# A four-layer attention stack on one core: scores computed in both orientations, two heads to a key tile, keys read back from memory

**Trace summary.** The page is one execution under the profiler, slowest core; times in us unless marked ns, Lnnn a source line. Parts: engine busy times, 40 slices in busy tenths (PEclk is TensorE's granted clock), DMA queues, the critical chain, the costliest instruction groups (busy, mean ns, idle before and its releaser), DMA issues.

```text
span 486.9 us, 10644 instructions
## 1 busy us (share of the span) xinstructions
PE 441.7 (91%) x3650; PEld 302.1 (62%) x3650; DVE 343.4 (71%) x962; ACT 308.9 (63%) x839; POOL 77.9 (16%) x86
## 2 busy tenths in 40 slices
PE   1869899998999898998999989999899999999995
PEld 0446566764776576666766666676566666656663
DVE  0265877778988976579665898888766677567671
ACT  1223777758786868687777766775557645556651
POOL 0105500003700270101801009110001100000000
PEclk9997999999999999999999999999999999999999
DMA  8900000000000000000000000000000000000000
GB/s 280 380 1 2 1 2 2 1 2 1 1 2 1 3 2 1 1 1 2 1 2 1 1 1 2 1 2 2 1 1 1 2 2 0 1 1 3 1 12 11
DMA packets 2292, 8.97 MB, mean 18 GB/s; under 512 B 320, under 2 KB 1472, under 8 KB 1984
## 3 DMA queue, kind: packets, MB, share of 16 engines
q1 hardware_dynamic: 2240, 8.30, 4.6%
HBM read 8.04 MB, written 0.26 MB: 17 GB/s over the span
## 4 chain that ended last, share of the span: by engine, by line
PE 68%; DVE 11%; issue 9%; ACT 8%; DMA 1%; POOL 1%; SPq 0%; DVEq 0%; ACTq 0%
PE ps_t L507 16%; PE ps_o L527 13%; PE ps_s L499 9%; PE ps_s L488 7%; DVE neg_max L650 4%; PE ps_o L534 3%; ACT probs L815 3%; PE ps_g L560 2%; PE ps_p L603 2%; ACT probs_t L824 2%; PE ps_p L613 2%; PE ps_g L564 2%; PE ps_g L572 1%; PE ps_g L553 1%; PE ps_g L580 1%
## 5 line engine op out<-in xcount | busy, mean ns | idle before, releaser
L507 PEld LDWEIGHTS ps_t<-w_sb,probs 128*128 128x128 f32 x912 | 107.8, 141 | 62.2 <-ACT probs L815 28.5
L507 PE MATMUL ps_t<-w_sb,probs 128*128 128x128 f32 x912 | 140.6, 276 | 4.5 <-ACT probs_t L824 2.8
L815 ACT ACTIVATE probs<-biased,neg_max 128x256 f32<-128x256 f32 (+1 forms) x128 | 78.6, 614 | 79.6 <-DVE neg_max L662 79.2
L815 ACT ACTIVATE probs<-ps_s,neg_max 128x512 f32<-128x512 f32 x132 | 90.9, 689 | 59.6 <-DVE neg_max L650 58.2
L650 DVE TENSOR_REDUCE neg_max<-ps_s 128x1 f32<-128x512 f32 x132 | 89.1, 684 | 34.5 <-PE ps_s L499 34.3
L670 DVE COPY probs_t<-ps_t 128x512 f32<-128x512 f32 (+1 forms) x130 | 80.3, 618 | 0.6 <-issue 0.4
L917 POOL TENSOR_SCALAR q_split_heads<-q_all,col_sb 128x256 fp32r<-128x256 f32 x56 | 51.0, 932 | 148.1 <-DVE q_split_heads L741 148.1
L527 PE MATMUL ps_o<-probs_t,vals 128*8 128x128 f32 (+2 forms) x1312 | 67.2, 276 | 2.4 <-DVE attn_high L690 0.8
L824 ACT COPY probs_t<-ps_t 128x512 f32<-128x512 f32 (+1 forms) x130 | 67.3, 518 | 2.8 <-PE ps_t L507 2.8
L662 DVE CUSTOM_DVE_ANT_0 biased<-ps_s,neg_mask 128x512 f32<-128x512 f32 x64 | 43.8, 686 | 31.1 <-PE ps_s L488 31.1
L527 PEld LDWEIGHTS ps_o<-probs_t,vals 128*8 128x8 f32 (+2 forms) x1312 | 50.6, 111 | 15.8 <-issue 14.6
(11 more groups left out here) (118 smaller groups left out, 556.0 us busy)
## 6 DMA issues: line engine op xcount, KB each, us to landing
w_sb<-rest_w SPq DMA_DIRECT2D x1, 4096.0 KB, 18.0
vals<-early_w SPq DMA_DIRECT2D x1, 1344.0 KB, 8.8
ctx_sb<-ctx_t SPq DMA_DIRECT2D x1, 512.0 KB, 4.4
bv_sb<-bv_row SPq DMA_DIRECT2D x1, 512.0 KB, 18.5
w_sb<-first_w SPq DMA_DIRECT2D x1, 384.0 KB, 3.1
x<-x_t SPq DMA_DIRECT2D x1, 256.0 KB, 3.3
vals<-dist SPq DMA_DIRECT2D x1, 256.0 KB, 9.8
attn<-mask SPq DMA_DIRECT2D x1, 256.0 KB, 10.1
```

The source lines that it names most:

```text
L507: mm = pe.transpose(ps_t[:, u.n % 2, c * P:(c + 1) * P], probs[:, u.n % 3, c * P:(c + 1) * P], w("ident"))
L815: act.activation(probs[:, u.n % 3, 0:s.keys], src, ACT.Exp, bias=neg_max[:, u.n % 8:u.n % 8 + 1], scale=-1.0 if s.bias else 1.0, accum_out ...
```

**Old kernel.**

| what | before |
|---|---|
| median of 3 runs | 490.06 us |
| the profiled execution's own time | 489.04 us |
| its span in the trace | 486.9 us |
| TensorE matmul busy | 441.7 us (91%), 3650 instructions |
| VectorE busy | 343.4 us (71%), 962 |
| ScalarE busy | 308.9 us (63%), 839 |
| GpSimd busy | 77.9 us (16%), 86 |
| chain that ended last | PE 68%, DVE 11%, issue 9%, ACT 8% |

**Reference program.**

```python
x = L0(x, ctx, ctx)       # 1 head of 128: softmax(q k^T) v + x
x = L1(x, ctx)            # self attention, 16 heads of 8, 256 keys, bias -slope*|i-j|   ("s")
                          # + LN, cross attention, 16 heads of 8, 512 keys               ("x")
                          # + LN, gated feed-forward of 512, LN
x = L2(x, ctx)            # LN, cross attention, 16 heads of 8, 512 keys, MLP of 512     ("2")
x = L3(x, ctx, ctx, mask) # 16 heads of 64, 512 keys, mask, projection, LN               ("3")
# one head:
attn = softmax(q @ k.T * scale + bias); out = attn @ v
```

**Change tried.** In stages 0, s, x and 2 the scores are computed twice. The first product, queries on partitions, serves only the row maximum, on VectorE. The maximum is split into a high and a low part, both are turned by TensorE for a group of four heads at once, and copied as two rows into the tile of queries, against two rows of ones in the tile of keys. The second product has keys on partitions and gives scores less their maximum; its exponential goes straight into the value product. There is no turn of probabilities, and the sums come out of the value product through columns of ones. Two heads share a key tile: rows 0 to 63 or 64 to 127 hold a tile's keys, and the queries of a head are placed in its 32 rows of a zeroed tile by DMA. The keys of x and 2 are computed once for all heads, split, written to memory and read back into the one tile per batch, `k_tiles`; those of s are moved into it by DMA. Glue steps are placed by their dependencies, and the last glue chain of one batch comes before the next. In stage 3 the units stay as they were; reciprocals and values are grouped in fours and its turned copies change buffers. Value biases are folded into the output biases.

```diff
-                pe.matmul(ps_s[:, u.n % 2, 0:s.keys], q, k[:, s.b * s.keys:(s.b + 1) * s.keys],
-                          start=True, stop=True).then_inc(scores_ready, 1)
...
-                for c in range(u.slot.chunks):
-                    mm = pe.transpose(ps_t[:, u.n % 2, c * P:(c + 1) * P], probs[:, u.n % 3, c * P:(c + 1) * P],
-                                      w("ident"))
...
-                dve.tensor_copy(probs_t[:, u.n % RING, 0:n], ps_t[:, u.n % 2, 0:n]).then_inc(copied["DVE"], 1)
...
-                act.activation(probs[:, u.n % 3, 0:s.keys], src, ACT.Exp, bias=neg_max[:, u.n % 8:u.n % 8 + 1],
-                               scale=-1.0 if s.bias else 1.0,
-                               accum_out=row_sum[:, u.n % 8:u.n % 8 + 1]).then_inc(exp_ready, 1)
...
+            def row(r):
...
+                    pe.matmul(to[:, 0:s.keys], q_tiles[:, s.b, r.hp, g.g, r.j, q], k_tiles[:, s.b, r.hp, g.g, 0:s.keys],
+                              start=True, stop=True).then_inc(row_full, 1)
...
+            def turned_maxima(item):
...
+                for qt in range(2):
+                    for j in range(heads):
+                        mm = pe.transpose(to[:, j * SQ + qt * P:j * SQ + (qt + 1) * P], maxima[:, 2 * qt + j, :], w("ident"))
...
+            def turned_scores(item):
+                g, hp, cc = item.args
+                s = g.slot
+                pe.wait_ge(turn_free, g.shift.m + 1)
...
+                        pe.matmul(banks[c], ident_b[:, :], dist_b[:, c, :].unsqueeze(1).to_broadcast([P, 2, SQ]),
+                                  start=True, stop=False)
...
+                        mm = pe.matmul(banks[c], k_tiles[:, s.b, hp, g.g, key:key + P],
+                                       q_tiles[:, s.b, hp, g.g, :, :].rearrange("p j q -> p (j q)"),
+                                       start=s.layer != "s", stop=True)
...
+            def value_products(v):
...
+                    for c in range(2):
+                        for i in range(4):
...
+                            mm = pe.matmul(o[32 * i:32 * (i + 1), high * SQ:(high + 1) * SQ],
+                                           v_head(s.layer, s.b * s.chunks + chunk, high * 4 + i, low),
+                                           p[:, c, i % 2, :], start=(g.g == 0 and chunk == 0), stop=final,
+                                           tile_position=(0, 32 * i))
...
+                    dve.tensor_reduce(to, src[:, 0:SK], AX.X, ALU.max, negate=True).then_inc(row_free, 1)
...
+            def split(g, r):
...
+                dve.tensor_copy(high.bitcast(F32R), src).then_inc(split_done, 1)
+                dve.wait_ge(split_done, 2 * g.n + 1)
+                dve.tensor_tensor(low.bitcast(F32R), src, high, ALU.subtract).then_inc(split_done, 1)
...
+                        ins = act.activation(to.rearrange("p c j q -> p (c j q)"), flat, ACT.Exp)
...
+                if name == "k_in":
...
+                        sp.dma_start(k_tiles[rows, b, hp, :, :].bitcast(F32),
+                                     k_dram[layer][rows, :, b * SK:(b + 1) * SK]).then_inc(k_back[b], 16)
...
+                elif name == "q_move":
...
+                    for i in range(4):
+                        rows, gs = slice(32 * i, 32 * (i + 1)), slice(2 * r, 2 * (r + 1))
+                        sp.dma_start(q_tiles[rows, b, i // 2, gs, i % 2, :].bitcast(F32),
+                                     queries[rows, gs, :]).then_inc(q_moved[b][r], 16)
```

The new table of ticks places a step one tick after what it needs, a group's rows after its queries' move, and every glue chain after the one before (`last_glue`):

```diff
+def at(step, tick):
+    step.tick = max([tick] + [s.tick + (0 if s.eng == step.eng == "PE" else 1) for s in step.after])
...
+def glue(slot, tick, last):
+
+    b, layer = slot.b, slot.layer
+    first = [last] + last_glue
...
+        if (_s.layer, _s.b, _g) in QREADY:
+            _cur = max(_cur, QREADY[_s.layer, _s.b, _g].tick + MOVE_TICKS)
```

More of the change, by code:

```diff
@@ L121 @@
[L121 to L149, removed]
@@ L196 @@
[L196 to L212, removed]
@@ L213 @@
[L213 to L242, removed]
@@ L245, in ctx_norm @@
[L245 to L259, removed]
@@ L262, in keys3_steps @@
-def keys3_steps(chunks):
-    return [step for c in chunks for half in range(B)
-            for step in (("PE", "keys3", c, half), ("ACT", "keys3_bias", c, half))]
-def values3_steps():
-    return [step for half in range(2) for c in range(NC // P)
-            for step in (("PE", "values3", c, half), ("DVE", "values3_bias", c, half))]
-def load(t):
-    pv = tick(t - PV_LAG)
-    products = {"centre": 1, "variance": 1, "fc": 8}
-    glue = sum(products.get(step[1], 4) for _, step, _ in GLUE_AT[t] if step[0] == "PE")
-    return glue + (1 if pv and pv.n in GROUP_OF_END else 0)
@@ L313, with __init__ @@
-LAST_X = max(u.n for u in UNITS if u.slot.layer == "x")
-def program(nc, first_w, rest_w, early_w, cols, bv_rows, bv3_row, x_t, ctx_t, dist, mask, out):
+        self.groups = []
+class Group:
+    def __init__(self, slot, g, n):
+        self.slot, self.g, self.n = slot, g, n
+        self.t_items = []
+class Row:
+    def __init__(self, group, hp, qt, j):
+        self.group, self.hp, self.qt, self.j = group, hp, qt, j
+        self.head = 2 * hp + j
+class Turned:
+    def __init__(self, kind, *args):
+        self.kind, self.args = kind, args
@@ new lines, with __init__ @@
+class Values:
+    def __init__(self, group, part, items):
+        self.group, self.part, self.items = group, part, items
+class Step:
+    def __init__(self, eng, name, *args, after=(), pv=None, turned=None, b=0):
+        self.keys_moved = False
+        self.eng, self.name, self.args, self.b = eng, name, args, b
+        self.after, self.pv, self.turned = list(after), pv, turned
+ROW_AT, TURN_AT, PV_AT, STEPS = {}, {}, {}, []
+MOVED = [0, 0]
+def at(step, tick):
+    step.tick = max([tick] + [s.tick + (0 if s.eng == step.eng == "PE" else 1) for s in step.after])
+    STEPS.append(step)
+    step.moved, step.keys_moved = list(MOVED), "k_move" in {s.name for s in STEPS}
+    return step
@@ new lines, with chain, norm @@
+SLOTS = [Slot(layer, b) for layer in "0sx23" for b in range(B)]
+SLOT = {(s.layer, s.b): s for s in SLOTS}
+GROUPS, ready = [], {("0", 0): 1, ("0", 1): 1}
+last_glue, last_o, last_pair = [], [], []
+QREADY, OFREE = {}, {}
+def chain(b, tick, first, steps):
+    out = list(first)
+    for s in steps:
+        s.b = b
+        s.after += out
+        out = [at(s, tick)]
+    return out
+def norm(b, tick, first, g, e, dst):
+    return chain(b, tick, first, [
+        Step("PE", "centre"), Step("ACT", "square"), Step("PE", "variance"), Step("ACT", "log"),
+        Step("ACT", "rstd"), Step("DVE", "scale", g, dst), Step("DVE", "shift", e, dst)])
@@ new lines, in q_stacks @@
+def q_stacks(b, tick, first, w, src, bias, layer):
+    before, splits, moves = list(first), [], []
+    for r in range(2):
+        pe = at(Step("PE", "q_stacks", w, src, r, after=before, b=b), tick)
+        scale = at(Step("DVE", "q_scale", bias, r, after=[pe], b=b), tick)
+        low = at(Step("ACT", "q_lo", r, after=[scale], b=b), tick)
+        split = at(Step("DVE", "q_split", r, after=[low], b=b), tick)
+        before = [scale]
+        splits.append(split)
+        moves.append(Step("SP", "q_move", r, layer, after=[split], b=b))
+        for g in (2 * r, 2 * r + 1):
+            QREADY[layer, b, g] = moves[r]
+    for move in moves:
+        at(move, tick)
+    MOVED[b] += 1
+    return [splits[1]]
@@ new lines, with __init__, last_layer @@
+VSREADY, KSREADY, FC0 = {}, {}, {}
+MOVE_TICKS, K_OUT_TICKS = 4, 2
+class Unit:
+    def __init__(self, n, row):
+        self.n, self.row, self.b, self.h, self.qt = n, row, row.group.slot.b, 4 * row.group.g + row.head, row.qt
+UNITS3, UNIT_AT, VALUES3, PROBS3 = [], {}, {}, []
+def last_layer(s, cur, last):
+    for p in range(PAIRS):
+        group = s.groups[p // 2]
+        ready_q = QREADY["3", s.b, p // 2]
+        i = s.b * PAIRS + p
+        cur = max(cur, ready_q.tick + 1)
+        if i >= 2:
+            cur = max(cur, VALUES3[i - 2][1].tick - TURN_LAG)
+        for qt in range(2):
+            for j in range(2):
+                row = Row(group, p % 2, qt, j)
+                ROW_AT[cur] = row
+                UNITS3.append(Unit(len(UNITS3), row))
+                row.unit = UNIT_AT[cur] = UNITS3[-1]
+                cur += 1
+            t = cur - 1 + TURN_LAG
+            while t in TURN_AT:
+                t += 1
+            item = TURN_AT[t] = Turned("probs3", UNITS3[-2])
+            item.tick, item.k = t, len(PROBS3)
+            PROBS3.append(item)
+        first_at = cur - 1
+        before = [VALUES3[i - 2][1]] if i >= 2 else []
+        rec = at(Step("DVE", "recips", i, after=before, b=s.b), max(first_at + 3, max(PV_AT) + 1))
+        val = at(Step("PE", "values3", i, after=[rec] + last, b=s.b), PROBS3[-1].tick + 2)
+        back = [VALUES3[i - 2][2]] if i >= 2 else []
+        turn = at(Step("ACT", "recip_turned", i, after=[val] + back, b=s.b), 0)
+        norm3 = at(Step("DVE", "normalise3", i, after=[turn], b=s.b), 0)
```

(149 more changed lines are left out.)

1298 lines of the change are left out of this document (701 added, 597 removed).

**After the run.** Slower: a run takes 2.4% more time than it did.

The changed kernel takes 502.0 us (median of 4 runs, 498.6 to 506.2) where the one before takes 489.5 us: a ratio of 1.024, with a 95% interval of 1.016 to 1.032. It is slower; whether by more than 2% is open, as the interval holds 1.02. The profiled execution took 498.58 us, its span is 496.8 us.

The account below looks back on a forecast made before the run. TensorE, with VectorE close behind, was taken to bound the kernel. 490 less 312 for the three middle layers, plus 186 for their new units, 33 glue and 10 start gave 407, stated as 405 us, range 378 to 434.

Parts of the forecast that it names:

- That the turns and copies go: Layers s, x and 2: four turns per unit (0.6 us each unit), probability copies, accumulator reads and reciprocal turns are removed.
- the 1.1 us a unit: Layers x and 2: two score products plus values, or maximum plus glue, take 1.1 us for each of 128 units.
- The start: Before layer s: grows by 10 us, as layer s now needs split and moved queries and keys first.
- Layer s: Its 64 units were estimated at 0.7 us each.
- The glue: Serial list through both batches: some 50 ticks without rows, at about 0.65 us each, add 33 us.
- The last layer: Its 256 units take 128 us; it keeps its turns and its TensorE bound, with no change in time.
- The rival named in the prediction: Between layer 0 and last layer: roughly 243 ticks still cost 1.3 us each, giving 504 us; slower had 0.02.

**Why the prediction was wrong.**

405 us was forecast, a gain of 85, and the kernel took 502.0 against 489.5. The main cause is that the new order makes TensorE wait more, on chains of steps that wait for each other, while its work fell much less than the sum assumed. TensorE's idle time in the span rose by 33.4 us (45.2 to 78.6) and its busy time fell by 23.5 (441.7 to 418.2): together the 9.9 us by which the span grew. The waits are those of the start and of layer s, 49.2 of the 78.6 us; from layer x on TensorE is busy 322.5 of 352.0 us. The 656 turns that went were some 101 us of its work, but the second score products (57.2 us), the distance products that go with them in layer s (10.5) and the turns of the maxima (16.2) came in. The busy time alone is more than the 405. About 18 us of the 418.2 are the lower clock (an estimate: half of the busy time spent at it, from windows of 1 us), so at full clock the work is some 400 us. Either way the forecast left next to nothing for waits. VectorE (busy 76 us less) and ScalarE (53 less) are busy no more than 73% of any stage. By stage:

- **That the turns and copies go: right.** 656 of 912 turns went, and layer 2 fell from 118.2 to 85.1 us. With the 64 rows of x at 71 us, the 1.1 us a unit that the sum took for x and 2 holds.
- **The start, forecast +10 us: +30.1.** This term missed by 20 us. Splitting and moving both queries and keys was seen; that in-order queues would put batch 1's values, context products and DMA issues in between was not. ScalarE's queue alone was held from 41.0 to 46.7 us by issues that write keys to memory. Moving them to another queue gave about 5 us in all.
- **Layer s, forecast 0.7 us a unit or 45 us: 78.6.** This is the worst term, 34 us. No working was given for the 0.7, and TensorE's busy time alone is 56.8 us there. A group of 8 rows takes 7.3 us from maximum to copy to product to exponential and back, 0.91 us a row with VectorE needed for 0.50; eight groups are 58 us, and the other 20 us are mostly the layer's first 25 us, with moves, a wait of 5.6 us for ScalarE's queue and a lower clock. With one of a group's two copies of maxima given to VectorE a group of s took 6.7 us, the rows of x 67.7 us in place of 71.3 and the kernel 5 to 6 us less, with TensorE's work unchanged: the chain inside a group counts. But layer s as a whole stayed at 78.5 us, so there it isn't the only limit. The 48 copies of two rows (28.2 us of ScalarE) weren't in the sum at all.
- **The glue, forecast 33 us without rows: 51.** The mechanism was right in part (a serial list longer than the other batch's rows), the size wasn't. In layer x no row of scores runs for 38.9 us, and for some 12 us in layer 2. Layer x therefore takes 110.2 us, as it did before (109.5): its whole gain is in that hole. A tick without rows was priced at 0.65 us. But TensorE is busy for 31.4 of the 38.9 us, 15.3 of them with projections for the last layer, which the term left out. With these cut to a few columns the hole shrank by 8 us. Without two norms (14 steps) it is 21.1 us; 7.5 us of projections left it in that run too, so a step was worth about 1 us (an estimate), more than the 0.65.
- **The last layer, forecast unchanged: +18.4.** Its own code hardly changed, its neighbours did. Every second pair of half-height score products no longer overlaps (1.90 us in place of 1.13; busy 47.8 us against 36.8), and it now holds four value projections, 7.9 us of busy time. With those cut to 64 columns the stage took 4.1 us less. How the rest divides, and whether the pairs cost their 11 us, wasn't tried. The Trainium skill ("TensorE: Matmul & The Clock Gate", section "The mechanism" of Part 3) says that products in different row groups of the array run together; the pairs at 1.13 us agree; in those of 1.90 us the second product waited for its bank to be read and didn't run beside the first.

The rival named in the prediction, ticks that still cost about 1.3 us because each waits for a hop, at 504 us, is near what came, in part by luck. From the first row of s to the last layer 273.9 us for 243 ticks are 1.13 us each, not 1.3, which is 42 us less than its 316; the start (+30 us, it had 10) and the last layer (+18, it had nothing) made up most of the difference. It also laid the ticks to waits alone, and from layer x on TensorE is busy 92% of the time. Slower had been given a chance of 2%.

How much is work and how much is chain differs by stage. With the second score product of x and 2 issued twice, between half and two thirds of the added 27.0 us was paid (14.6 us in those layers, 17.6 us in the whole), and with 30 us of projections left out 17.6 us came back. Without two norms, which are 14 steps a batch and little of TensorE's time, 13 us came back. So both lie on the path, and no run divides the 502.0 us between them.

The clock adds to the loss, by how much is open. TensorE was granted its lower level (1.2 GHz) for about 57 us of the span, worked out from the mean clock as 2 x (1 - 0.943) x 496.8, above all between 40 and 100 us, after it had waited up to 8.3 us at a time; before it was 8 us. What that costs depends on where it falls. In the start of the profiled execution it fell between 45 and 57 us, in waits: with idle products put into the waits the start ran at full clock, and its end didn't move (66.11 against 66.18 us). In the profiled execution without the two norms, whose start has the same code, it fell at 21 to 33 us, on products that others wait for: the same value products took 3.78 us in place of 1.99, the stretch 12.1 us in place of 7.8, and the first row of s came 4.2 us later. Of some 10.2 us at the lower level there (2 x (1 - 0.58) x 12.1) 4.3 us were lost. In 33 executions of seven kernels after the change, a hundredth less of mean clock within one kernel goes with 3.3 us more, and 0.991 to 0.939, the means of the two kernels, would be 17 us. That is an association; even so the kernel would be at about 485 us, 80 above the forecast. When idle products in waits raised the mean clock to 0.973 the kernel took 503.3 to 506.6 us, but layers x and 2 paid for the added products. The Trainium skill ("TensorE: Matmul & The Clock Gate", section "HAM oscillation — how this bites in real kernels") counts half of the time at the lower clock as lost. The 4.3 of 10.2 us come near it; the stretch in waits differs from it, as there nothing was lost.

**What to carry to other kernels.**

When a change takes work out of a stage that several engines share, price what is left by its chain for one round, and not by its busiest engine alone. If batches cover each other's serial glue, shorter rows uncover it: compare the glue's chain, at what a step costs behind other work in an in-order queue, with the time of the rows that should hide it. Add up TensorE's remaining work as well: here the forecast of 405 us lay below its busy time of 418.2. And look at the stages after the change: the last layer, whose units stayed as they were, took 18 us longer.

**What the runs showed of the hardware.**

- An operation of VectorE on 32 partitions by 512 elements took 682 ns where one on 128 partitions took 690: four strips cost nearly four times as much. On ScalarE a copy of 2 partitions by 512 took 588 ns, one of 128 partitions by 512 took 574.
- Four DMA issues of 512 KB each held the issuing queue for 1.1, 0.5, 1.75 and 3.96 us in a row, and nothing else of that engine ran in the last two. In SyncE's queue such four held that one for 0.6, 0.6, 2.2 and 2.5 us.
- Two float32 products of 64 rows and 512 columns in different row halves took 1.13 us together, 1.90 us when the second had to wait for its bank.
- The kernel with more idle time on TensorE had a lower granted clock (0.939 on average against 0.991).
- The same products of layer 0, with the same code ahead of them, ran at full clock in one profiled execution and at the lower level in another: a row of its value products took 1.99 and 3.78 us, and the stretch around them 7.8 and 12.1 us. A low stretch of the clock in TensorE's waits moved nothing (66.18 us against 66.11).
